# The opening of a two-image kernel: norms in halves, index steps on GpSimd, and the first chunk written by VectorE instead of by DMA

**Profiler page.** The page is one execution under the profiler, slowest core; times in us unless marked ns, Lnnn a source line. Parts: engine busy times, 40 slices in busy tenths (PEclk is TensorE's granted clock), DMA queues, the critical chain, the costliest instruction groups (busy, mean ns, idle before and its releaser), DMA issues.

```text
span 653.3 us, 4590 instructions; the slowest of 8 cores (645.7 to 653.3 us)
## 1 busy us (share of the span) xinstructions
PE 376.8 (58%) x1208; PEld 126.8 (19%) x1208; DVE 529.3 (81%) x443; ACT 319.9 (49%) x383; POOL 388.5 (59%) x225
## 2 busy tenths in 40 slices
PE   1854461075978734884458257555966673446476
PEld 0722110021533201221012012111311120011012
DVE  2354421758799899799989999998999999999965
ACT  3213461459356655478157526843772377243403
POOL 1001100436947599579948977794799769966630
PEclk9967875585587975977578657958866877557569
DMA  5001107930570029203763493357115631840201
GB/s 171 0 1 66 32 4 209 267 102 20 150 221 34 32 76 256 91 3 99 202 184 97 115 273 131 110 175 233 32 37 167 220 96 52 229 142 32 96 2 64
DMA packets 23458, 73.88 MB, mean 113 GB/s; under 512 B 3204, under 2 KB 3716, under 8 KB 22920
## 3 DMA queue, kind: packets, MB, share of 16 engines
q1 hardware_dynamic: 22432, 71.84, 36.9%
q10 hardware_dynamic: 1000, 1.74, 0.9%
HBM read 56.27 MB, written 13.11 MB: 106 GB/s over the span
## 4 chain that ended last, share of the span: by engine, by line
DVE 43%; PE 14%; POOL 13%; issue 11%; DMA 9%; ACT 6%; SPq 2%; DVEq 0%; POOLq 0%; ACTq 0%
DVE state L1083 24%; DVE banks L1075 14%; POOL state L623 8%; DMA xs<-xn 3%; DMA dtq<-dt_scratch 2%; DMA uq<-u_scratch 2%; PE banks L1238 2%; PE banks L1341 2%; PE banks L1286 2%; DMA ym<-in_words 1%; PE banks L1369 1%; PE banks L1319 1%; PE banks L1299 1%; PE banks L1436 1%; ACT decays L828 1%
## 5 line engine op out<-in xcount | busy, mean ns | idle before, releaser
L623 POOL TENSOR_TENSOR state<-state,cg 128x1024 f32<-128x1024 f32 x127 | 296.7, 2353 | 135.0 <-DVE state L1083 101.5
L1083 DVE TENSOR_TENSOR_SCAN state<-decays,banks 128x1024 f32<-128x1024 f32 x128 | 292.5, 2285 | 4.6 <-DVE where L993 0.5
L828 ACT ACTIVATE decays<-dtq,a_neg 128x1024 f32<-128x1024 f32 x128 | 143.3, 1142 | 164.6 <-DMA dtq<-dt_scratch 104.6
L1075 DVE TENSOR_TENSOR banks<-banks,uq 128x1024 f32<-128x1024 f32 x128 | 157.6, 1231 | 37.6 <-DMA uq<-u_scratch 18.0
L1369 PE MATMUL banks<-state,late_w 128*32 128x512 f32 x512 | 102.6, 828 | 51.0 <-POOL state L623 50.9
L1351 PE MATMUL banks<-bcs,late_w 32*128 32x512 f32 x128 | 53.2, 913 | 104.9 <-DVE banks L1075 97.8
L1238 PE MATMUL banks<-xs,wtap 128*128 128x512 f32 x64 | 39.3, 771 | 46.2 <-DMA xs<-xn 30.1
L1351 PEld LDWEIGHTS banks<-bcs,late_w 32*128 32x128 f32 x128 | 14.0, 252 | 138.8 <-issue 138.8
L1369 PEld LDWEIGHTS banks<-state,late_w 128*32 128x32 f32 x512 | 13.9, 125 | 121.5 <-POOL state L623 99.6
L579 POOL TENSOR_TENSOR gsm<-gm 128x2 f32<-128x2 f32 x4 | 0.8, 192 | 55.9 <-DVE gm L981 55.9
L1238 PEld LDWEIGHTS banks<-xs,wtap 128*128 128x128 f32 x64 | 15.4, 254 | 73.4 <-issue 41.7
(11 more groups left out here) (176 smaller groups left out, 487.1 us busy)
## 6 DMA issues: line engine op xcount, KB each, us to landing
dtq<-dt_scratch SPq DMA_DIRECT2D x32, 512.0 KB, 8.0
uq<-u_scratch SPq DMA_DIRECT2D x32, 512.0 KB, 8.5
cg<-c_scratch SPq DMA_DIRECT2D x32, 512.0 KB, 4.5
xs<-xn SPq DMA_DIRECT2D x16, 256.0 KB, 5.0
x_scratch<-xt SPq DMA_DIRECT2D x2, 1024.0 KB, 6.2
dt_scratch<-rl SPq DMA_DIRECT2D x8, 256.0 KB, 2.2
dt_scratch<-rl SPq DMA_DIRECT2D x16, 128.0 KB, 2.5
u_scratch<-e_z SPq DMA_DIRECT2D x8, 256.0 KB, 2.2
```

The source lines that it names most:

```text
L623: pool.tensor_tensor(v, v, cg[:, k % C_SLOTS, :], ALU.mult).then_inc(gated, 1)
L828: act.activation(decays[:, n % DECAYS, :], dtq[:, g % NQ, :], ACT.Exp, scale=a_neg[:, g:g + 1]).then_inc(decayed, 1)
L1075: dve.tensor_tensor(product, bp, uq[:, g % NQ, :], ALU.mult).then_inc(bx_done, 1)
L1083: dve.tensor_tensor_scan(state[:, n % STATES, :], decays[:, n % DECAYS, :], product, 0.0, ALU.mult, ALU.add).then_inc(scanned, 1)
```

**Timings so far.**

- time, median of 3 runs: 653.87 us
- the profiled execution: 655.07 us
- its span, slowest core (core 5): 653.3 us (all cores: 645.7 to 653.3)
- busy: VectorE, GpSimd, TensorE, ScalarE: 529.3, 388.5, 376.8, 319.9 us
- chain that ended last, by engine: DVE 43%, PE 14%, POOL 13%, issue 11%, DMA 9%, ACT 6%
- VectorE in 40 slices of the span, tenths busy: `2354421758799899799989999998999999999965`
- first multiply of the scan part starts at: 113.06 us

**Computes.**

```python
# x: (16, 256, 32, 32): 256 channels, 1024 pixels per image
def block_a(x, words):                      # words: 256 x 256
    f = x / norm(x, over channels)          # per pixel
    d = words / norm(words, over channels)
    dist = (1 - einsum('bchw,nc->bnhw', f, d)) / 2
    index = argmin(dist, over words)
    near = min(dist, over words) < 0.625
    return where(near, words[index], x)

def block_b(x, ...):
    xn = layer_norm(x over channels) * g + b
    # 4 chunks of 64 channels; each is a sequence of 1024 pixels
    for chunk in 4:                         # 128 inner channels, 16 states
        xi, z = split(in_proj @ chunk)
        xc = silu(conv4(xi) + conv_b)       # causal, along the pixels
        dt_, B, C = split(x_proj @ xc)
        dt = softplus(dt_proj @ dt_ + dt_b)
        h = exp(dt * A) * h + dt * xc * B   # scan over the 1024 pixels
        y = (sum over states of h * C + D * xc) * silu(z)
        out_chunk = out_proj @ y + skip * chunk
    return proj @ layer_norm(out) + proj_b

x = x + block_a(group_norm(x), words)
x = x + block_b(group_norm(x), ...)
```

**Modification.**

- TensorE computes the pixel norms in two halves (`set_norm0`, `set_norm1`), each ahead of the similarities that it belongs to; ScalarE takes each half's reciprocal root by itself.
- Of the four numbering steps `a_which`, three go from VectorE to GpSimd; VectorE keeps the last.
- In layer norm's scaling VectorE scales channels 0 to 127 and GpSimd channels 128 to 255, both per half of the pixels; VectorE orders the halves as variance, centring, scaling, writing. The scaling of `wp` moves ahead of them.
- VectorE writes chunk 0 of `xs` itself, both copies, per half of the pixels (`set_xs`), and `prep_xc` waits for one half at a time.
- SyncE has no load of chunk 0; it requests chunk 1 of `xs` in its place, ahead of the stores of chunk 0's C, dt and u. Chunk 2 is requested where it was.
- ScalarE's `a_xn1` moves behind the preparation of the first chunk, and one table load moves ahead of `prep_raw`.

```diff
-PE_FIRST = (["a_group0", "set_words", "a_norm0", "a_norm1"] + [f"a_sim{i}{k}" for i in range(4) for k in range(2)]
+PE_FIRST = (["a_group0", "set_words"]
+            + [n for h in range(2) for n in [f"set_norm{h}"] + [f"a_sim{i}{k}" for i in (2 * h, 2 * h + 1) for k in range(2)]]
...
             store_x2(0)
-            await_(su_mem, 2)
-            load_chunk(0, 0, "pro", -1)
+            load_chunk(1, 0, "pro", -1)
             store_c(0, 0)
...
             load_c(0, 1)
-            for c in range(1, 3):
-                load_chunk(c, 0, "pro", -1)
+            load_chunk(2, 0, "pro", -1)
...
+                elif kind == "pro":
+                    h = int(name[-1])
+                    pool.wait_ge(al_rs, h + 1)
...
+                    v = gt[:, 1, h * HALF:(h + 1) * HALF]
+                    pool.tensor_tensor(v, v, rs[:, h, :], ALU.mult).then_inc(al_n, 1)
...
-            for name in ("a_mom0", "a_newton0", "a_mom1", "a_newton1", "a_scale0"):
+            for name in ("a_mom0", "a_newton0", "a_which0", "a_which1", "a_which2", "a_mom1", "a_newton1",
+                         "a_scale0", "a_scale1"):
...
-                    act.wait_ge(rn_done, t + 1)
+                    act.wait_ge(rn_done, i // 2 + 1 if kind == "pro" else t + 2)
...
+                elif name.startswith("set_rn"):
...
+                    four = slice(4 * h, 4 * h + 4)
+                    rsqrt(rn[:, four], rn_l[:, four], mb[:, bank, four], 0.0, rn_ln, h + 1, rn_done)
...
                 elif name.startswith("a_xn"):
 
+                    if kind == "pro":
+                        act.wait_ge(first_scaled, 2)
                     act.wait_ge(al_n, 2 * t + 2)
...
-            for name in ("a_rstd0", "a_affine00", "a_affine01", "a_rn", "a_near0", "a_near1",
-                         "a_near2", "a_near3", "a_index0", "a_index1", "a_sum10", "a_rstd1", "a_affine10",
+            for name in ("a_rstd0", "a_affine00", "a_affine01", "set_rn0", "a_near0", "a_near1",
+                         "set_rn1", "a_near2", "a_near3", "a_index0", "a_index1", "a_sum10", "a_rstd1", "a_affine10",
...
-            for name in ("a_xn0", "a_xn1"):
-                do(name, "pro", -1, 0)
+            do("a_xn0", "pro", -1, 0)
             act.wait_ge(su_done, 1)
-            for name in ("prep_silu_x", "prep_raw0", "prep_raw1"):
+            do("prep_silu_x", "pro", -1, NC - 1)
+            act.preload_act_table_set("natural_log_exp_and_others")
+            for name in ("prep_raw0", "prep_raw1", "prep_dt_exp", "prep_dt_ln", "prep_bc0", "prep_bc1"):
                 do(name, "pro", -1, NC - 1)
-            act.preload_act_table_set("natural_log_exp_and_others")
-            for name in ("prep_dt_exp", "prep_dt_ln", "prep_bc0", "prep_bc1"):
-                do(name, "pro", -1, NC - 1)
-
+
+            do("a_xn1", "pro", -1, 0)
...
-                    for j in range(NJ):
-                        v = gt[:, j, h * HALF:(h + 1) * HALF]
-                        last = dve.tensor_tensor(v, v, rs[:, h, :], ALU.mult)
-                    last.then_inc(al_n, 1)
+                    v = gt[:, 0, h * HALF:(h + 1) * HALF]
+                    dve.tensor_tensor(v, v, rs[:, h, :], ALU.mult).then_inc(first_scaled, 1)
+                elif name.startswith("set_xs"):
+
+                    h = int(name[-1])
+                    dve.wait_ge(first_scaled, h + 1)
+                    for lo in (0, 1):
+                        last = dve.tensor_scalar(xs[DM * lo:DM * lo + DM, 0, PAD + lo + h * HALF:PAD + lo + (h + 1) * HALF],
+                                                 gt[0:DM, 0, h * HALF:(h + 1) * HALF], col[0:DM, C_G:C_G + 1],
+                                                 col[0:DM, C_B:C_B + 1], ALU.mult, ALU.add)
+                    last.then_inc(s_xs[0], 16)
...
             for i in range(4):
                 do(f"a_pick{i}", "pro", -1, 0)
-                do(f"a_which{i}", "pro", -1, 0)
+            do("a_which3", "pro", -1, 0)
...
-            for name in ("a_gm1", "a_affine10", "a_affine11", "a_var0", "a_ctr0", "a_var1", "a_ctr1", "a_scale1"):
+            for name in ("a_gm1", "a_affine10", "a_affine11"):
                 do(name, "pro", -1, 0)
...
             dve.sem_inc(su_done, 1)
+            dve.wait_ge(su_mem, 2)
+            for name in ("a_var0", "a_ctr0", "a_scale0", "set_xs0", "a_var1", "a_ctr1", "a_scale1", "set_xs1"):
+                do(name, "pro", -1, 0)
...
-                    pe.wait_ge(s_xs[cm], 32 * (bm + 1))
+                    pe.wait_ge(s_xs[cm], 16 * (h + 1) if kind == "pro" else 32 * (bm + 1))
...
+                elif name.startswith("set_norm"):
+
+                    pe.wait_ge(a_sqd[0], NJ)
+                    bank = enter(kind, b, (name, 0))
+                    for i in range(4 * h, 4 * h + 4):
+                        for j in range(NJ):
+                            last = pe.matmul(mb[:, bank, i:i + 1], cd[:, j, i * P:(i + 1) * P], onef[:],
+                                             start=(j == 0), stop=(j == NJ - 1))
+                    last.then_inc(m_full[bank], 1)
```

More of the change, by code:

```diff
@@ L325, in build @@
         s_cst = sem("c_stored")
+        first_scaled = sem("first_half_scaled")
         a_gsd = [sem(f"moments_ready{g}") for g in range(2)]
@@ L602, in do @@
                     pool.tensor_tensor(xt[:, j, :], xt[:, j, :], gt[:, j, :], ALU.add).then_inc(x2_done, 1)
+                elif kind == "pro":
+                    h = int(name[-1])
+                    pool.wait_ge(al_rs, h + 1)
+                    bank, use = banks(kind, b, (f"a_mean{h}", 0))
+                    pool.wait_ge(m_free[bank], use)
+                    v = gt[:, 1, h * HALF:(h + 1) * HALF]
+                    pool.tensor_tensor(v, v, rs[:, h, :], ALU.mult).then_inc(al_n, 1)
                 else:
@@ L774, in do @@
                                        bias=gsm[:, 5, j:j + 1]).then_inc(a_aff[g], 1)
+                elif name.startswith("set_rn"):
+                    bank, use = banks(kind, b, (f"set_norm{h}", 0))
+                    act.wait_ge(m_full[bank], use)
+                    four = slice(4 * h, 4 * h + 4)
+                    rsqrt(rn[:, four], rn_l[:, four], mb[:, bank, four], 0.0, rn_ln, h + 1, rn_done)
+                    act.sem_inc(m_free[bank], 1)
                 elif name == "a_rn":
@@ L779, in do @@
                     at_least(act, index_done, 4 * t)
-                    rsqrt(rn[:], rn_l[:], mb[:, bank, 0:NT], 0.0, rn_ln, t + 1, rn_done)
+                    rsqrt(rn[:], rn_l[:], mb[:, bank, 0:NT], 0.0, rn_ln, t + 2, rn_done)
                     act.sem_inc(m_free[bank], 1)
```

**Outcome.** Change in run time: -2.4%.

With the change the kernel takes 638.35 us (median of 4 runs, 636.72 to 639.52); the kernel before took 654.03 us beside it (653.07 to 654.61). The ratio is 0.976, with a 95% interval of 0.9733 to 0.9787: 15.7 us less. The profiled execution took 637.64 us, and its cores span 630.3 to 635.9 us. All medians here are of executions in the chip's faster state; one execution of the kernel before, of 660.8 us with cores 4 to 7 at a granted clock of 0.66 to 0.67, is left out of the times beside the experiments.

What follows compares the result with a forecast made beforehand. The prediction took VectorE as nearly always busy behind the prologue and the first chunk's fifth step. Its terms summed as 3.5 + 8 + 7 = 18.5 us, from 653.9 to 635.4 us, range 630.5 to 642.

Steps and rivals of the forecast that it cites:

- index part: Prologue, norms and similarities: with half the norms moved behind two similarity blocks, ScalarE's first block starts earlier; 3.5 us saved.
- layer norm to the convolution: Prologue: the convolution's matmuls on chunk 0 end at 79.5 us instead of 87.6; 8 us saved.
- first chunk: First chunk's fifth step: with chunk 1 of `xs` requested early, 7 us of VectorE's 7.63 us wait should go.
- the last block still waits for all the matmuls: Index part: the reason for expecting 3.5 us in all, not the sum with the three numbering steps VectorE loses.
- the forecast's 77 us: Layer norm to convolution: time when root, scaling and writing are done and the second half's matmuls can start.
- an earlier start should reach the end undiminished: Behind the prologue and the first chunk's fifth step: VectorE is nearly always busy, so all 18.5 us should reach the end.

**Why the prediction came out as it did.**

Forecast were 635.4 us out of 3.5 us in the index part, 8 us from layer norm to the convolution, and 7 us in the first chunk, handed on undiminished. Measured were 638.35 us: 15.7 us saved where 18.5 were forecast. The direction and the three places were right. The three stretches gave 5.2, 6.05 and 7.8 us, 19.1 together: that this lies so near 18.5 is luck, as two terms were too small by 1.7 and 0.8 us and one too large by 2. The step that all of it reaches the end failed.

**The main cause is the loss of two waits for DMAs that bring chunks of `xs`, the convolution's input.** A chunk is 16 steps of one multiply and one scan on VectorE. VectorE stood 7.8 us (mean of the cores) before the first chunk's fifth multiply, because TensorE's list has the next chunk's convolution ahead of the matmuls that spread B for this multiply, and that chunk was requested last. Requested first, the wait is gone on every core. With the request put back alone the kernel took 642.18 us, 3.8 us more, and a wait of 7.98 us stood there again on its slowest core; with the early request alone added to the kernel before it took 647.52 us instead of 653.14, 5.6 us less. The other is chunk 0: with its DMA put back alone the kernel took 643.97 us, and the stretch from the first mean matmul to the exponential took 31.4 us, as before the change (31.1), where the change has 25.0. The rest is the index part, the search for the nearest word, worth about as much as either.

The time of the slowest core varies by some us between runs; the mean span over all cores and all runs of a kernel is steadier. The same edits by both:

| | time | mean span | difference |
|---|---|---|---|
| the change | 638.35 | 632.4 | |
| request for the next chunk late again | 642.18 | 637.2 | +4.9 |
| chunk 0 by DMA again | 643.97 | 637.2 | +4.8 |
| norms whole, numbering on VectorE again | 642.2 | 637.6 | +5.2 |
| only the numbering on VectorE again | 637.22 | 632.6 | +0.2 |
| chunk 0 written after both halves are scaled | 637.54 | 633.1 | +0.7 |
| the kernel before | 653.14 | 648.3 | |
| the same with the early request alone | 647.52 | 642.7 | -5.6 |

**Index part: 3.5 us forecast, 5.2 us measured in its stretch.** Here TensorE computes pixel norms and similarities, and VectorE picks the best word of each block and numbers it. What was wrong is "the last block still waits for all the matmuls". Before, the last similarity matmul ended at 34.3 us and VectorE picked that block only at 40.1: the wait was for VectorE, whose rounds of pick and numbering took 3.1 us or more each. Core 5 before:

```profile
25.48 8.84 PE L1299 MATMUL banks<-wordn_t,gt 128*128 128x256 f32 x32
40.10 0.75 DVE L990 MAX8 best<-sim_last 128x8 f32<-128x256 f32 x2
```

With the change the last pick came 1.6 us behind the last matmul (36.36 and 34.77). Counted from the norms' start, the matmuls ended only 1.3 us earlier (14.7 us instead of 16.0, mean of the cores), so a last block that waits for them would have gained that much at most. With norms whole and numbering on VectorE again the stretch took 25.65 us instead of 20.35 and the kernel 642.2 us, 3.9 more; with the numbering alone back, 22.2 us, and 637.22 us of time, which can't be told from the change. So the halves of the norms carry 3.5 us, because VectorE's first pick comes 3.4 us earlier (8.4 us behind the norms' start instead of 11.8), and the numbering 1.8, which was left out. That 3.5 was also the number forecast is luck as far as the last block goes: the reason given for it does not hold.

**Layer norm to convolution: 8 us forecast, 6.05 us measured** from the first mean matmul to the end of the exponential. The mis-sized term is scaling and writing: on core 1 the second half's matmuls started 16.6 us after the first mean matmul (75.44 - 58.81), where the forecast's 77 us are 14.8 us after it (77 - 62.2). The two writes of a half took 1.92 us, together with VectorE's own scaling 2.6 us. Writing the same amount is cheaper when GpSimd isn't in the way. The writes' own durations on core 1:

```profile
L1044 DVE TENSOR_SCALAR xs<-gt,early_w x4: 540/951/1362, 68.7 to 74.8; 64x512 f32<-64x512 f32 x4
```

These are shortest, median and longest in ns. The long ones are the first of each half, and they end 0.28 us after GpSimd's multiply of the other channels: that started at 68.06 and took 1.76 us, to 69.82, and the write started at 68.74 and took 1.36 us, to 70.10. Taking 0.54 us as the price of a write, GpSimd's multiply costs VectorE some 0.8 us per half on the path, about what VectorE saves by not doing that multiply itself (0.69 us); this is an estimate, no run has the direct write without the split. The Trainium skill (SBUF — State Buffer, "Who interferes with whom") says that VectorE and GpSimd share one pair of ports, which a VectorE instruction in a two-port mode (`tensor_scalar` among them) and a GpSimd instruction can't use together: whoever issues first holds it for the whole instruction, and the other is blocked. The trace agrees: GpSimd issued first, and the write took 1.36 us beside 0.54.

The overlap of the first half's matmuls with the second half's layer norm is real in its stretch, 2.4 us: with both halves written at the end it took 27.4 us. But the kernel took 637.54 us, no more than the change. So writing without a DMA is what is shown to pay, and the halves are not.

**First chunk: 7 us forecast, 7.8 us measured** between first and fifth multiply, of which 1.6 us come back by the 16th scan.

**The step that failed: "an earlier start should reach the end undiminished".** Of 19.1 us saved in three stretches 15.65 us reach the mean span. For the prologue the step held: with the late request, the first multiply comes 11.0 us earlier than in the kernel before (100.1 and 111.1), and the mean span is 11.1 us shorter. It failed for the wait that was removed behind it. The early request takes 7.5 us out of its stretch (24.76 and 17.25) and 4.9 us out of the mean span; added alone to the kernel before, 8.1 and 5.6.

Where it goes: 1.56 us return between the fifth multiply and the 16th scan, and the same in each kernel that requests chunk 1 early (47.7 to 48.1 us; 46.2 in both that don't). That the early request brings this back is shown by these runs. How is read from the rows: the 7.8 us wait had given ScalarE and TensorE time to get ahead. Now VectorE waits for the second image's group sums, whose matmul comes behind ScalarE's work: 1.37 to 2.20 us by core, 1.70 on average, where it waited 0.21 before and waits 0.21 again with the late request, on every core. These 1.5 us are nearly all of the 1.56. Core 1 after the change:

```profile
131.76 1.06 ACT L738 ACTIVATE gt<-xt 128x1024 f32<-128x1024 f32 x1
132.97 0.39 PE L1303 MATMUL banks<-gs,early_w 128*128 128x4 f32 x2 [2.85 <-ACT gt L738]
133.39 0.16 DVE L998 COPY gm<-banks 128x4 f32<-128x4 f32 x1 [1.46 <-PE banks L1303]
155.37 1.23 DVE L1099 TENSOR_TENSOR banks<-banks,uq 128x1024 f32<-128x1024 f32 x1 [4.75 <-PE banks L1387]
```

and the two waits of VectorE on core 5 before it:

```profile
149.78 0.16 DVE L981 COPY gm<-banks 128x4 f32<-128x4 f32 x1 [0.21 <-PE banks L1276]
171.75 1.23 DVE L1075 TENSOR_TENSOR banks<-banks,uq 128x1024 f32<-128x1024 f32 x1 [3.77 <-PE banks L1351]
```

The 13th multiply's longer wait for the spread of B (4.75 and 3.77 us) is seen on three of the eight cores only, and there the ninth multiply waits less by as much (0.52 and 1.49 us on core 1); it costs nothing. No run moved ScalarE's work to test the account. Another 1.86 us return between the 16th and the 64th scan. There single cores of one execution differ by 4.7 us (198.3 to 203.0), and the six kernels of the experiments take 199.4 to 200.1 us, so its size is uncertain and its cause stays open.

**What to carry to other kernels.**

When one engine waits in the steady part, look not only at who released it but at what stands ahead of that in the releaser's own list: here a matmul waiting for the last of many queued DMAs held a small matmul that VectorE needed, and moving one request was worth 5.6 us by itself. In a serial prologue a copy through a DMA queue costs its latency (here 4.4 us from the request, 76.64, to the first matmul behind it, 81.02) plus slower matmuls after the idle time; an engine that can write the result where it is needed saved 6.4 us of its stretch and 4.8 us of the mean span here. A long wait lets the other engines get ahead, so expect a part of it back once it is removed (here 1.6 of 7.8 us within the chunk), and where a series of rounds ends, check which of the two ends last, the supplier or the engine that consumes.

**What the runs showed of the hardware.**

- VectorE and GpSimd delay each other on SBUF to SBUF work. GpSimd's 128x512 multiply took 1.77 us each time it started 0.05 us after a VectorE multiply with two SBUF inputs, and 1.27 us in the kernel before, where VectorE's work beside it was mostly subtractions with a PSUM operand; VectorE's 64x512 write took 0.54 us with GpSimd idle and 1.36 us behind GpSimd.
- TensorE's clock between layer norm and the convolution. The table below has three stages: the mean matmuls of layer norm, the convolution matmuls of the first half, and those of the second. The first half's came 2.9 us after TensorE's last work and ran at a granted clock of 1.00, which is 2.4 GHz (0.49 us an instruction, 1.96 over 4); the second half's came after another 2.7 us idle, at 0.67 (0.72 us), where the first two still took 0.64 to 0.70 us each and the last two 1.06. Before the change, after 9.6 us idle, the granted clock was 0.58 in the stretch of these matmuls (0.83 us over 8), and six of the eight took 1.06 to 1.19 us. With both halves written at the end, after 6.7 us idle, it was five of the eight (0.78 us over 8). The length of the idle time alone does not settle it: with norms whole and numbering on VectorE again two of the eight cores had the same 2.9 us idle, and their first half's matmuls began at 1.19 and 1.06 us each. Table by stage of core 1 after the change, with busy time and count of TensorE, its weight loads, VectorE, ScalarE and GpSimd, then granted clock, DMA share and GB/s; the last line is core 5 before:

```profile
58.00:68.00 10.00, 9.07 (x16) 3.76 (x16) 3.69 (x9) 3.95 (x6) 0.00 (x0) 0.76 0.00 1
68.00:75.00 7.00, 1.96 (x4) 0.67 (x4) 6.68 (x9) 2.90 (x4) 3.53 (x2) 1.00 0.00 0
75.00:79.00 4.00, 3.56 (x6) 1.50 (x6) 0.39 (x1) 2.10 (x3) 0.00 (x0) 0.67 0.47 98
...
81.00:88.00 7.00, 6.98 (x10) 2.86 (x10) 0.00 (x0) 1.02 (x2) 0.00 (x0) 0.58 0.00 0
```
